# Last stage of a two-layer transformer kernel: gated feed-forward steps interleaved with the last four 4-bit steps, later dequantization of three slices, a shorter y chain

**Profiler page.** The page is one execution under the profiler, slowest core; times in us unless marked ns, Lnnn a source line. Parts: engine busy times, 40 slices in busy tenths (PEclk is TensorE's granted clock), DMA queues, the critical chain, the costliest instruction groups (busy, mean ns, idle before and its releaser), DMA issues. The chain is left out here.

```text
span 362.6 us, 4901 instructions; the slowest of 8 cores (357.6 to 362.6 us)
## 1 busy us (share of the span) xinstructions
PE 312.4 (86%) x1846; PEld 220.5 (61%) x1846; DVE 253.8 (70%) x327; ACT 194.1 (54%) x345; POOL 149.1 (41%) x130
## 2 busy tenths in 40 slices
PE   0696978689999999799998857998799977999996
PEld 0464757455645655455354526887677766888885
DVE  5897536789786876962456987799769999932113
ACT  1459372155577775677957623554279912363321
POOL 5334210012432503624122772669344756675430
PEclk9999999999999999989999985999899998999999
DMA  6700000140001001001300202225122120002001
GB/s 185 228 0 1 2 0 2 49 98 2 2 2 38 23 0 61 0 1 61 105 14 1 60 0 68 51 58 116 47 71 54 49 72 0 2 0 58 2 1 58
DMA packets 9967, 14.87 MB, mean 41 GB/s; under 512 B 2356, under 2 KB 5176, under 8 KB 9944
## 3 DMA queue, kind: packets, MB, share of 16 engines
q1 hardware_dynamic: 9944, 14.57, 15.1%
HBM read 13.97 MB, written 0.52 MB: 40 GB/s over the span
## 5 line engine op out<-in xcount | busy, mean ns | idle before, releaser
L676 DVE TENSOR_REDUCE kept_mx<-t_ps 128x2 f32<-128x1024 f32 x64 | 62.6, 1019 | 19.4 <-PE t_ps L661 18.3
L1056 ACT ACTIVATE t_pr<-t_ps 128x512 f32<-128x512 f32 (+3 forms) x128 | 49.5, 439 | 42.3 <-PE t_ps L1128 40.6
L1128 PE MATMUL t_ps<-kept_qs,kept_ks 128*128 128x512 f32 (+3 forms) x192 | 61.1, 386 | 5.0 <-ACT t_pr L1056 2.1
L1021 POOL TENSOR_SCALAR_AFFINE_SELECT t_pr<-t_pr 128x512 f32<-128x512 f32 x32 | 21.5, 672 | 95.7 <-ACT t_pr L1056 95.7
L661 PE MATMUL t_ps<-kept_ks,kept_qs 128*128 128x512 f32 (+3 forms) x160 | 46.3, 371 | 5.6 <-DVE kept_mx L676 5.6
L1128 PEld LDWEIGHTS t_ps<-kept_qs,kept_ks 128*128 128x128 f32 x192 | 34.0, 189 | 27.1 <-ACT t_pr L1056 15.8
L1323 POOL TENSOR_TENSOR b_fl<-b_gg,b_fh 128x512 fp32r<-128x512 f32 x23 | 34.2, 1488 | 31.8 <-ACT b_fh L1376 31.8
L1053 ACT ACTIVATE t_pr<-t_ps,kept_prefix 128x512 f32<-128x512 f32 x64 | 39.3, 689 | 13.1 <-PE t_ps L1128 12.7
L1112 PE MATMUL t_ps<-t_pr,kept_vv 128*32 128x512 f32 (+3 forms) x384 | 41.3, 502 | 1.8 <-POOL t_pr L1021 1.5
L1555 DVE TENSOR_TENSOR b_gg<-b_ps,b_gg 128x512 f32<-128x512 f32 x24 | 16.3, 678 | 36.6 <-ACT b_gg L1369 36.6
L661 PEld LDWEIGHTS t_ps<-kept_ks,kept_qs 128*128 128x128 f32 x160 | 26.9, 190 | 23.7 <-DVE kept_mx L676 18.9
(11 more groups left out here) (231 smaller groups left out, 736.1 us busy)
## 6 DMA issues: line engine op xcount, KB each, us to landing
early_stage<-in_w_swiglu SPq DMA_DIRECT2D x4, 512.0 KB, 4.0
early_stage<-in_gu_codes SPq DMA_DIRECT2D x8, 256.0 KB, 2.6
early_stage<-in_gu_scales SPq DMA_DIRECT2D x64, 32.0 KB, 2.0
a_xb<-in_x SPq DMA_DIRECT2D x2, 512.0 KB, 8.7
early_stage<-in_dn_codes SPq DMA_DIRECT2D x4, 256.0 KB, 2.6
early_stage<-in_dn_scales SPq DMA_DIRECT2D x32, 32.0 KB, 2.1
b_raw_out<-in_w_out SPq DMA_DIRECT2D x2, 512.0 KB, 3.9
a_raw<-in_w SPq DMA_DIRECT2D x1, 960.0 KB, 9.0
```

The lines of the kernel that those rows point to most:

```text
L676: return nc.vector.tensor_reduce(dst, scores, AX_X, ALU.max)
L1021: nc.gpsimd.affine_select(out=d, in_=d, compare_op=ALU.is_ge, fill=0.0, base=0, pattern=[[0, G], [1, P]], channel_multiplier=-1)\
L1056: nc.scalar.activation(pr[:, k % P_SLOTS, i, off:CW], ps[:, score_bank(G * k + i), off:CW], ACT.Exp, scale=float(D) ** -0.5).then_inc(exp_ ...
L1128: nc.tensor.matmul(ps[:, score_bank(u), off:CW], ks[:, i % 2, g, kt * P:kt * P + P], qs[:, 2 * g + i // 2, c * CW + off:c * CW + CW], star ...
```

**Starting point.**

| what | before |
|---|---|
| time, median of 3 (lowest, highest) | 364.47 us (364.4, 365.02) |
| the profiled execution: time, span of its slowest core | 364.36 us, 362.6 us |
| spans of the eight cores | 357.6 to 362.6 us |
| TensorE busy, share of the span | 312.4 us, 86% |
| VectorE busy | 253.8 us, 70% |
| ScalarE busy | 194.1 us, 54% |
| GpSimd busy | 149.1 us, 41% |
| window 290 to 320 us: TensorE, VectorE busy | 25.2 us, 28.7 us |
| window 330 to 350 us: TensorE, VectorE busy | 20.0 us, 3.5 us |

**Reference program.**

```python
def _L1_attn_ref(x, w_qkv, w_swiglu, w_out):
    qkv = _rms(x) @ w_qkv.T
    q, k, v = jnp.split(qkv, 3, axis=-1)
    q = _rms(q)
    k = _rms(k)
    w = jnp.exp(k)
    kv_cum = jnp.cumsum(w * v, axis=1)
    w_cum = jnp.cumsum(w, axis=1)
    y = jax.nn.sigmoid(q) * (kv_cum / (w_cum + 1e-06))
    uv = y @ w_swiglu.T
    u, g = jnp.split(uv, 2, axis=-1)
    return x + u * jax.nn.silu(g) @ w_out.T
...
def _L1_ffn_ref(x, ...):        # Wg, Wu, Wd: 4-bit codes times scales of blocks of 32
    gate = xt @ Wg.T            # 256 -> 2048
    up = xt @ Wu.T
    return (gelu(gate) * up) @ Wd.T
...
x = x + _L0_attn_ref(xn, ...) + _L0_ffn_ref(xn, ...)
xn = _layernorm(x)
x = x + _L1_attn_ref(xn, ...) + _L1_ffn_ref(xn, ...)
```

**Patch.** The order of the steps becomes a list. Steps 0 to 11 are followed by the gated steps 16 and 17, then 18, 12, 19, 13, 20, 14, 21, 15, and 22, 23. The constants below count places in that list. Slice 8 is dequantized at place 8 (before at 6), slices 9, 10 and 11 at 11, 12 and 14 (before at 7, 9 and 11). The reciprocals and the product of y come at places 10 and 11, and y is converted at place 12 (before at 14). At a place the dequantization stands ahead of that place's part of the y chain.

```diff
-DEQUANT_AT = {0: 3, 1: 4, 2: 5, 4: 6, 5: 7, 6: 8, 7: 9, 9: 10, 11: 11}
+DEQUANT_AT = {0: 3, 1: 4, 2: 5, 4: 6, 5: 7, 8: 8, 11: 9, 12: 10, 14: 11}
...
-RECIPROCAL_AT = {EXP_AT + 3: (0,), EXP_AT + 4: (1,), EXP_AT + 5: (2,), EXP_AT + 6: (3,)}
-Y_AT = EXP_AT + 7
-
-CUM_K_AT, CUM_V_AT, QUOT_AT, MUL_AT = EXP_AT + 1, EXP_AT + 2, EXP_AT + 3, EXP_AT + 6
-OUT_HI_AT = {15: 0, 17: 1}
+CUM_K_AT, CUM_V_AT, QUOT_AT, MUL_AT = EXP_AT + 1, EXP_AT + 2, EXP_AT + 3, EXP_AT + 4
+RECIPROCAL_AT = {QUOT_AT: (0, 1), MUL_AT: (2, 3)}
+Y_AT = EXP_AT + 5
+OUT_HI_AT = {Y_AT: 0, Y_AT + 3: 1}
+
+BEFORE_Y, BETWEEN = 12, 2
+ORDER = list(range(BEFORE_Y)) + list(range(MF, MF + BETWEEN))
+for i in range(MF - BEFORE_Y):
+    ORDER += [MF + BETWEEN + i, BEFORE_Y + i]
+ORDER += range(MF + BETWEEN + MF - BEFORE_Y, STEPS)
+
+
+def place(step):
+    return ORDER.index(step)
...
-            for i in range(EARLY_LOADS, SLICES):
+            for i in range(EARLY_LOADS, SLICES - 2):
                 load_slice(sp, early, packed, i)
-            for i in range(2):
-                load_out(i)
+            load_out(0)
+            for i in range(SLICES - 2, SLICES):
+                load_slice(sp, early, packed, i)
+            load_out(1)
...
-                    act.wait_ge((ug_ready, ug_ready, summed)[kind], QUARTER * (q + 1))
+                    act.wait_ge((ug_ready, ug_ready, summed)[kind], place(QUARTER * (q + 1) - 1) + 1)
...
-                                     ACT.Gelu_apprx_tanh if u < MF else ACT.Silu).then_inc(act_done, 1)
+                                     ACT.Gelu_apprx_tanh if ORDER[u] < MF else ACT.Silu).then_inc(act_done, 1)
...
+                step = ORDER[u]
+                if step < MF:
...
                 else:
-                    if u == MF:
+                    if step == MF:
                         pe.wait_ge(yl_done, 1)
```

More of the change, by code:

```diff
@@ L1482, in up_gate @@
                     pe.wait_ge(f_done, u - 1)
-                if u < MF:
-                    q, c = u // QUARTER, (u % QUARTER) * P
+                step = ORDER[u]
+                if step < MF:
+                    q, c = step // QUARTER, (step % QUARTER) * P
                     for i in range(2):
-                        if u % QUARTER == 0:
+                        if step % QUARTER == 0:
                             pe.wait_ge(early["slice_lo"], 3 * q + i + 1)
@@ L1492, in up_gate @@
                 else:
-                    if u == MF:
+                    if step == MF:
                         pe.wait_ge(yl_done, 1)
                     for i in range(2):
-                        w = (1 - i) * DFF + (u - MF) * P
+                        w = (1 - i) * DFF + (step - MF) * P
                         for k in range(KE):
@@ L1509, in sum_out @@
                     pe.wait_ge(prefix_added, KE)
-                if u < MF:
-                    s = 3 * (u // QUARTER) + 2
-                    if u % QUARTER == 0:
+                step = ORDER[u]
+                if step < MF:
+                    s = 3 * (step // QUARTER) + 2
+                    if step % QUARTER == 0:
                         pe.wait_ge(early["slice_lo"], s + 1)
-                    hi, lo = (h[:, u % 2, (u // 2 % 2) * E:(u // 2 % 2) * E + E] for h in ring[s % RING])
+                    hi, lo = (h[:, step % 2, (step // 2 % 2) * E:(step // 2 % 2) * E + E] for h in ring[s % RING])
                 else:
-                    if u in (MF, MF + MU // 2):
-                        pe.wait_ge(wout_lo, 1 if u == MF else 2)
-                    hi, lo = woh[:, u - MF, :], wol[:, u - MF, :]
+                    if step in (MF, MF + MU // 2):
+                        pe.wait_ge(wout_lo, 1 if step == MF else 2)
+                    hi, lo = woh[:, step - MF, :], wol[:, step - MF, :]
                 for t in range(TC):
```

**Predicted.** Two bounds were taken: VectorE, full from about 270 to 319 us and ending in y, then TensorE behind it. Before, y's gain, four more steps and the clock restart summed: 364.5 - 3 + 16.6 + 1 = 379 us, range 373.5 to 383.5.

**Effect.** The edit cost 4.7% of the run time.

| what | before | after |
|---|---|---|
| time, median | 364.65 us (4 runs, 364.4 to 365.02) | 381.89 us (4 runs, 381.42 to 382.18) |
| ratio after / before, 95% interval | | 1.0471 [1.0453, 1.0489] |
| profiled execution: time, span of its slowest core | 364.36 us, 362.6 us | 381.63 us, 379.9 us |
| spans of the eight cores | 357.6 to 362.6 us | 374.5 to 379.9 us |
| TensorE busy, share of the span | 312.4 us, 86% | 317.3 us, 84% |

The kernel became 17.2 us slower, and the span of every core grew, by 14.9 to 19.7 us. All times and ratios in this document are of undisturbed executions.

What follows compares the result with a forecast made beforehand.

Steps and rivals of the forecast that it cites:

- VectorE makes y up to about 319 us, TensorE bounds what follows: Last stage: VectorE is full from about 270 to 319 us, ending in y; behind it TensorE bounds, steps 4.16 us apart.
- Four more steps behind the wait cost 16.6 us: TensorE: steps behind the wait for y go from 8 to 12, four more of 4.16 us, adding 16.6 us.
- y comes some 3 us earlier, near 319.5 us at TensorE: VectorE's chain to y gets shorter, so y reaches TensorE some 3 us earlier, near 319.5 us.
- The slices cancelled: VectorE, multiply at 288.17 us to y's product: two dequantizations before (slices 10, 11) and two now (8, 9), no net change.
- 1.2 us for two multiplies: VectorE ahead of y's product: four multiplies of steps instead of six, saving about 1.2 us.
- 1 us for less contention: VectorE ahead of y: less contention with GpSimd (the 128x1024 row at 309.13 took 2.20 us) may save 1 us.
- Restart at a lower clock for about 1 us: TensorE, idle for more than 15 us before y, probably restarts at a lower clock for about 1 us.
- Switches between gelu and silu and the late slices fit in the slack or cost a fraction of a microsecond: Extra gelu and silu switches, and slices 9 to 11 behind y, fit each step's slack or cost a fraction of a microsecond.
- The way to the other side: VectorE's contention and waiting vanish, y ready at 305 us or earlier, TensorE never idles long: about 362 us; chance of faster 0.04.

**Why the prediction was right.**

The forecast was 379 us, slower by 14.5 us; measured were 381.9 us, slower by 17.2 us, in the range and in the forecast direction. The main cause of the loss: VectorE needs until about 315.7 us to make y, which the gated steps multiply, and the change leaves TensorE only 12 steps to do in that time instead of 16, so it stands idle for 14.6 us waiting for y and has four more steps of 4.16 us (16.6 us) to do afterwards. In the kernel with slices 8 to 11 back in their old places, the order of the steps alone put back took 9.0 us off (381.7 to 372.7 us).

- **VectorE makes y up to about 319 us, TensorE bounds what follows.** Right of the kernel before, as forecast. After the change VectorE was still busy 9.90 of the 10 us from 300 to 310 us and ended y at about 315.7 us, and the last steps were 4.15 us apart with TensorE full.
- **Four more steps behind the wait cost 16.6 us.** Right as a mechanism. That one comparison, in the order alone, shows 9.0 us of it. The other 8.2 us stay with the short y chain in plain order, for a like reason: ScalarE converts y ahead of the gelu of step 12, and TensorE can get only to step 14 before it waits. In that trace step 14 began 6.0 us later than before the change and was 2.7 us longer at the lower clock. 12, 14 and 16 steps beside the making of y gave 381.9, 372.7 and 364.5 us.
- **y comes some 3 us earlier, near 319.5 us at TensorE.** Right in the number: the first gated matmul ran at 319.37 us. The slices cancelled, as argued: the two dequantizations in the chain took 7.2 us before and after; and VectorE idled 7.21 and 3.37 us where the two others had stood beside the exponentials, as forecast. The two terms named, 1.2 us for two multiplies and 1 us for less contention, give 2.2 us and not 3. From the multiply of place 8 to y's product VectorE took 29.3 us before and 26.4 us after, 2.9 us less: 1.1 us by the multiplies and 1.7 us by four others (the product ahead of the sums, the two cumulative sums and the quotient: 11.8 us before, 10.1 us after). The 128x1024 operation named for the contention took 2.20 us before and 2.17 us after, so it gave nothing, and no run shows why the four became shorter. That the sum came out at 3 us is luck in part.
- **Restart at a lower clock for about 1 us.** Too small; this is the term that was mis-sized most. The twelve 128x512 matmuls of the first gated step ran 0.43 us apart instead of 0.23, at a granted clock of 0.50 (320 to 324 us), and with the sums behind them this took 2.7 us more. With the wait filled by 60 extra matmuls they ran 0.23 us apart and the stretch behind y was 2.4 us shorter. The Trainium skill, page TensorE: Matmul & The Clock Gate, section "Wait — 56ns, not 53.3ns?", gives 426.7 ns between matmuls of 512 columns at 1.2 GHz and 215.7 ns at 2.4 GHz. The trace agrees with the first (0.43 us) and shows 0.23 us for the second; the sums here go by 0.23 us.
- **Switches between gelu and silu and the late slices fit in the slack or cost a fraction of a microsecond.** Nearly. There are eight more instructions on ScalarE (353 for 345), all of them table loads of 1.28 us, and 10.5 us more of busy time, and no wait of TensorE ends on one. The page ScalarE: Activation LUTs of the Trainium skill, section "What ACT_TABLE_LOAD costs", adds a drain of 1380 ns to a load of 1283 ns; here the trace shows the load at that size and the next activation 0.01 us behind it (315.80 + 1.28 to 317.09, in the kernel whose TensorE does not wait for y), so the measurement decides: 1.28 us a switch. The slices and output weights queued behind y cost one wait of 1.0 us, not a fraction. Moving the slices back ahead of y changed nothing in the whole (381.7 us): y then came 2.2 us later, and the stretch behind it was 2.1 us shorter.
- **The way to the other side, y at 305 us because contention goes away,** did not happen. Leaving out the reciprocals took 6.7 us off VectorE's chain and gave 5.5 to 6.1 us back. An estimate from these rows: with y 14.6 us earlier, at about 305 us, the wait and the 2.7 us at the lower clock would both be gone, 17.3 us together, which gives about the time of the kernel before and not the 362 us named for this case.

The two terms that fell short, by 1.7 us for the clock and by 1.0 us for the wait for output weights, are 2.7 of the 2.9 us between forecast and measurement.

**What to carry to other kernels.**

When one engine makes the operand that another waits for, count the work that the waiting engine still has beside it: moving that work behind the wait costs its full length unless the operand comes earlier by as much. Shortening a chain counted in steps does not shorten it in time; here y is converted two places earlier (12 instead of 14) and came 3 us earlier, and what was taken from ahead of it were four steps of TensorE's work. Look also at what stands in line behind the operand on the other engines: taking TensorE's own wait away gave back only 5.5 us, since ScalarE's next activation stood behind y too and the output weights came late.

**What the runs showed of the hardware.**

The idle time cost more than its length: behind 14.6 us of idle time TensorE took 5.9 us of full work (319.37 to 325.2 us) at the 1.2 GHz level before it rose to 2.4 GHz, and behind 6.0 us of idle time, in the kernel with the plain order of steps, again all twelve matmuls of a step were 0.43 us apart. With the slices put back ahead of y only eight were, behind 20.4 us of idle time, and seven behind 5.8 us in the kernel whose TensorE does not wait for y: in these four traces a longer idle time was not followed by a longer slow stretch. The clock also fell under work: in the kernel before, TensorE idled 2.15 us, ran six matmuls 0.23 us apart from 302.75 us on, and then, without a pause, the next six 0.43 us apart (granted clock 0.50 from 306 to 307.5 us):

```profile
302.75 0.50 PE L55 MATMUL b_ps<-kept_ks,kept_qs 128*128 128x512 f32 x1 [2.15 <-DVE b_gg L1555]
...
304.34 0.80 PE L55 MATMUL b_ps<-kept_ks,kept_qs 128*128 128x512 f32 x1
304.93 0.63 PE L56 MATMUL b_ps<-kept_ks,kept_qs 128*128 128x512 f32 x1
```

A fill of 60 plain matmuls in the wait kept the granted clock at 1.00 from 310 to 330 us and did not slow VectorE's chain: from the multiply of place 8 to y's product it took 313.71 - 287.33 = 26.4 us, as without it.
